# Last five tiles: two taps in a row, two stores each, three rows of four of them on GpSimd, tap products earlier in tile 20

## The edit

In tiles 19 to 23 VectorE makes its first two taps in a row, then chunk b 0, the third tap, and chunks b 1 and b 2 of the same tile; in tile 19 the cell sums of the last group now stand ahead of the second tap, and total behind the third. ScalarE seeds rows "d" of the next tile between chunks b 0 and b 1, ahead of lift and hidden of the last group. Tiles 19 to 22 leave in two stores (the upper part through chunk b 0, then the rest). In tile 20 make_taps and spread_taps stand earlier in the order of TensorE. In tiles 19, 21, 22 and 23 GpSimd makes rows 0 to 2, VectorE rows 3 to 15, the chunks b begin at row 16, and the second chunk s has 6 rows instead of 7. The diagonals for tiles 20 and 23 stand ahead of the column-0 work of tiles 18 and 21. The functions for rows take the tile's number; calls changed only by that are left out.

```diff
+POOL_ROWS = 3
...
-    return 3 if k == 0 else 1
+    return 3 if k == 0 else 2 if k > TAIL else 1
...
+def shared(k):
+    return k > TAIL and k != TAIL + 2
+
+
+def rows_made(k):
+    return sum(1 for j in range(k + 1) if shared(j))
+
+
+def top_d(k):
+    return POOL_ROWS if shared(k) else 0
+
+
+def top_b(k):
+    return D_ROWS + 1 if shared(k) else D_ROWS
+
+
+def top_s(k):
+    return top_b(k) + B_CHUNKS * B_ROWS
...
+    return top_s(k) + c * S_ROWS, min(H, top_s(k) + (c + 1) * S_ROWS)
...
+            for k in range(TAIL + 1, TILES - 1):
+                sp.wait_ge(edge_out, k + 1)
+                sp.wait_ge(b_out, B_CHUNKS * k + 1)
+                sp.wait_ge(d_out, k + 1)
+                sp.wait_ge(pool_rows_out, rows_made(k))
+                store(k, 0, b_rows(k, 0)[1])
+                sp.wait_ge(b_out, B_CHUNKS * (k + 1))
+                sp.wait_ge(s_out, evictions(k, S_CHUNKS))
+                store(k, b_rows(k, 1)[0], H)
+
             k = TILES - 1
             sp.wait_ge(s_out, evictions(k, 1))
-            store(k, *s_rows(0))
+            store(k, *s_rows(k, 0))
             sp.wait_ge(edge_out, TILES)
-            sp.wait_ge(b_out, B_CHUNKS * k + 2)
+            sp.wait_ge(b_out, B_CHUNKS * k + 1)
             sp.wait_ge(d_out, TILES)
-            store(k, 0, b_rows(1)[1])
+            sp.wait_ge(pool_rows_out, rows_made(k))
+            store(k, 0, b_rows(k, 0)[1])
+            sp.wait_ge(b_out, B_CHUNKS * TILES)
+            store(k, b_rows(k, 1)[0], b_rows(k, 2)[1])
             sp.wait_ge(s_out, evictions(k, S_CHUNKS))
-            store(k, *s_rows(1))
-            sp.wait_ge(b_out, B_CHUNKS * TILES)
-            store(k, *b_rows(2))
+            store(k, *s_rows(k, 1))
...
+            def share(k, which, slot):
+
+                rows, cols, ocols = window(0, POOL_ROWS, which)
+                to = shares[:, slot, :].rearrange("p (r c) -> p r c", c=W)[:, :, ocols]
+                n = W - 1
+                eng.tensor_tensor(to, grid(k)[:, rows, cols],
+                                  weight(k, which).rearrange("p (r c) -> p r c", r=1).broadcast_to([P, POOL_ROWS, n]),
+                                  ALU.mult).then_inc(shares_done, 1)
+
+            def add_share(k, which, slot, done):
+
+                ocols = window(0, POOL_ROWS, which)[2]
+                part = shares[:, slot, :].rearrange("p (r c) -> p r c", c=W)[:, :, ocols]
+                to = result(k)[:, 0:POOL_ROWS, ocols]
+                eng.tensor_tensor(to, to, part, ALU.add).then_inc(done, 1)
+
+            def pool_rows(k):
+
+                turn = rows_made(k) - 1
+                to = leaving(k)[:, 0:POOL_ROWS * W]
+                eng.tensor_tensor(to, above_rows(k, 0, POOL_ROWS), weight(k, UP).broadcast_to([P, POOL_ROWS * W]),
+                                  ALU.mult).then_inc(pool_rows_sum, 1)
+                share(k, LEFT_UP, 0)
+                share(k, RIGHT_UP, 1)
+                share(k, LEFT, 2)
+                pool.wait_ge(pool_rows_sum, 4 * turn + 1)
+                eng.tensor_tensor(to, to, bias[:, k % PER:k % PER + 1].broadcast_to([P, POOL_ROWS * W]),
+                                  ALU.add).then_inc(pool_rows_sum, 1)
+                pool.wait_ge(pool_rows_sum, 4 * turn + 2)
+                pool.wait_ge(shares_done, 3 * turn + 3)
+                add_share(k, LEFT_UP, 0, pool_rows_sum)
+                pool.wait_ge(pool_rows_sum, 4 * turn + 3)
+                add_share(k, RIGHT_UP, 1, pool_rows_sum)
+                pool.wait_ge(pool_rows_sum, 4 * turn + 4)
+                add_share(k, LEFT, 2, pool_rows_out)
...
-                n = TOP_S
+                n = top_s(k)
+                if t == 0 and k >= TAIL:
+                    diagonals(k + 2)
...
+                    if top > 0:
+                        pool_rows(k)
...
-                if t == 0:
+                if t == 0 and k < TAIL:
...
-                if k > 1:
+                if 1 < k <= TAIL + 1:
                     finish_b(k - 1, 2)
                 tap(k, LEFT_UP).then_inc(tap0_done, 1)
                 if k == 0:
                     sum_ahead(AHEAD - 1)
+                if k > TAIL:
+                    if k == TAIL + 1:
+                        sum_ahead(TILES - 1)
+                        weigh_cells(LAST)
+                    if t == 2 and ahead:
+                        gained_step(g + 1)
+                    tap(k, RIGHT_UP).then_inc(tap2_done, 1)
+                    if t == 2 and ahead:
+                        coef_steps(g + 1)
+                    finish_b(k, 0)
+                    tap(k, LEFT).then_inc(d_out, 1)
+                    if t == 1 and ahead:
+                        total_step(g + 1)
+                    finish_b(k, 1)
+                    finish_b(k, 2)
+                    continue
...
-                if k == TAIL + 1:
-                    sum_ahead(TILES - 1)
-                    weigh_cells(LAST)
...
-            finish_b(TILES - 1, 2)
...
                     seed_b(k + 1, 0)
+                    if k > TAIL:
+                        seed_d(k + 1)
                     if t == 1 and g + 1 == LAST:
                         lift_relu(g + 1)
                     seed_b(k + 1, 1)
                     if t == 1 and g + 1 == LAST:
                         hidden_relu(g + 1)
-                    seed_d(k + 1)
+                    if k <= TAIL:
+                        seed_d(k + 1)
                 if t == 1 and g + 1 < LAST:
                     hidden_relu(g + 1)
...
                 begin_b(k, 0)
+                if t == 2 and g + 1 == LAST:
+                    make_taps(g + 1)
                 begin_s(k, 0)
                 add_s(k, 0, LEFT_UP)
                 if k == 0:
                     pe.wait_ge(diag_done, TAPS)
                 end_b(k, 0)
                 add_s(k, 0, RIGHT_UP)
-                if t == 2 and ahead:
+                if t == 2 and g + 1 < LAST:
                     make_taps(g + 1)
+                if t == 2 and g + 1 == LAST:
+                    spread_taps(g + 1)
                 begin_b(k, 1)
                 end_s(k, 0)
                 begin_s(k, 1)
                 end_b(k, 1)
                 if t == 1 and g + 1 < LAST:
                     mix(g + 1)
-                if t == 2 and ahead:
+                if t == 2 and g + 1 < LAST:
                     spread_taps(g + 1)
                 add_s(k, 1, LEFT_UP)
```

More of the change, by code:

```diff
@@ L38 @@
 S_CHUNKS = 2
-TOP_B = D_ROWS
-TOP_S = TOP_B + B_CHUNKS * B_ROWS
 BANK_G, BANK_B, BANK_D, BANK_S = 0, 2, 5, 7
@@ L107, in stores, with b_rows, s_rows @@
 def stores(k):
-    return 3 if k == 0 else 1
+    return 3 if k == 0 else 2 if k > TAIL else 1
 def landed(k):
     return 16 * sum(stores(j) for j in range(k % OUT_BUFS, k, OUT_BUFS))
+def shared(k):
[8 more added lines that the diff above has]
+    return top_b(k) + B_CHUNKS * B_ROWS
 def evictions(k, c):
     return 2 * (S_CHUNKS * k + c)
[L119 to L124, removed]
+def b_rows(k, c):
+    return top_b(k) + c * B_ROWS, top_b(k) + (c + 1) * B_ROWS
+def s_rows(k, c):
+    return top_s(k) + c * S_ROWS, min(H, top_s(k) + (c + 1) * S_ROWS)
 def build(nc, x, early, narrow, wide, out):
@@ L165, in build @@
         edges = sb("edges", [P, 2, 2, H])
+        shares = sb("shares", [P, TAPS - 1, POOL_ROWS * W])
         expo = sb("expo", [P, 1])
@@ L213, in acc_b, with acc_s, acc_d @@
             return banks[:, BANK_B + c, 0:B_ROWS * W]
[L215 to L220, removed]
+        def acc_s(k, c):
+            first, end = s_rows(k, c)
+            return banks[:, BANK_G + c, 0:(end - first) * W]
+        def acc_d(k):
+            return banks[:, BANK_D:BANK_S, :].rearrange("p b f -> p (b f)")[:, D_EDGE + top_d(k) * W:D_EDGE + top_b(k) * W]
         gate_out = banks[:, BANK_G:BANK_B, :].rearrange("p b f -> p (b f)")[:, BANK - GATE_HALF:BANK + GATE_HALF]
@@ L333, in build @@
         edge_begun = sem("edge_begun")
+        shares_done = sem("shares_done")
+        pool_rows_sum = sem("pool_rows_sum")
+        pool_rows_out = sem("pool_rows_out")
         edge_out = sem("edge_out")
@@ L361, in _ @@
             sp.wait_ge(b_out, 2)
-            store(0, b_rows(0)[0], b_rows(1)[1])
-            for k in range(TILES - 1):
+            store(0, b_rows(0, 0)[0], b_rows(0, 1)[1])
+            for k in range(TAIL + 1):
                 sp.wait_ge(conv_s, S_CHUNKS * (k + 1))
@@ L371, in _ @@
                 if k == 0:
-                    store(k, 0, TOP_B)
-                    store(k, b_rows(2)[0], H)
+                    store(k, 0, top_b(k))
+                    store(k, b_rows(k, 2)[0], H)
                 else:
                     store(k)
+            for k in range(TAIL + 1, TILES - 1):
[7 more added lines that the diff above has]
+                store(k, b_rows(k, 1)[0], H)
             k = TILES - 1
             sp.wait_ge(s_out, evictions(k, 1))
-            store(k, *s_rows(0))
+            store(k, *s_rows(k, 0))
             sp.wait_ge(edge_out, TILES)
```

(52 more changed lines are left out.)

## The program it belongs to

```python
def reference(x, ...):                      # x: (32, 96, 56, 56) float32
    # channel attention
    g = relu(bn(einsum('nchw,oc->nohw', x, wg1))).mean((2, 3))
    xg0 = (relu(tanh(g @ wg2.T + bg2)) + beta)[0]      # of image 0: chooses one DCT basis for each channel
    filt = ...                                         # (96, 7, 7)
    xp = x.reshape(n, c, 7, 8, 7, 8).mean(axis=(3, 5)) # 49 cells
    y = relu(bn((xp * filt).sum((2, 3)) @ w1d[:, :, 1].T + b1d))
    x = x * y[:, :, None, None] + x
    # a depthwise 3x3 convolution whose weights depend on the image
    t = relu(bn(x.mean(axis=(2, 3)) @ w1.T))
    wt = (t @ w2.T + b2) * MASK                        # 4 taps live: three above, one to the left
    return depthwise_conv3x3(x, wt) + bias
```

## The kernel as it stood

| | before |
|---|---|
| time, median of 3 runs | 199.06 us |
| the profiled execution: its time / its span | 199.37 us / 197.6 us |
| mean granted clock of TensorE | 0.983 |
| TensorE busy (products) | 184.4 us (93%) |
| VectorE busy | 167.5 us (85%) |
| ScalarE busy | 151.5 us (77%) |
| GpSimd busy | 132.4 us (67%) |
| DMA, mean over the span | 401 GB/s |

### Profiler output for the unedited kernel

One profiled execution on the slowest core, in us unless ns is written; L12 is line 12 of the kernel. 1 busy time (PEld: TensorE's weight loads), 2 busy tenths in 40 slices (PEclk: granted clock), 3 DMA queues, 4 the chain that ended last, 5 costly groups with the idle time before them and its releaser, 6 DMA issues.

```text
span 197.6 us, 4470 instructions
## 1 busy us (share of the span) xinstructions
PE 184.4 (93%) x1678; PEld 102.9 (52%) x1678; DVE 167.5 (85%) x265; ACT 151.5 (77%) x254; POOL 132.4 (67%) x113
## 2 busy tenths in 40 slices
PE   7899999989999999999999999999999989999950
PEld 3457865644645564456545654565356435565520
DVE  1338859999999989998999899989879899889970
ACT  3021017597999989998999899989997987899960
POOL 0063009999499979997999799899686896081000
PEclk9999996999999999999999999999999999999996
DMA  5999999999999999999999999999999999977887
GB/s 172 359 427 411 430 427 426 424 421 406 330 378 434 434 420 427 425 431 427 427 429 423 422 432 433 427 427 424 428 427 423 427 433 419 427 300 328 333 335 315
DMA packets 8821, 79.26 MB, mean 401 GB/s; under 512 B 1088, under 2 KB 1728, under 8 KB 2912
## 3 DMA queue, kind: packets, MB, share of 16 engines
q1 hardware_dynamic: 8352, 78.69, 95.9%
q10 hardware_dynamic: 448, 0.29, 0.5%
HBM read 40.44 MB, written 38.54 MB: 400 GB/s over the span
## 4 chain that ended last, share of the span: by engine, by line
PE 45%; DVE 19%; DMA 13%; issue 9%; ACT 7%; POOL 3%; ACTq 1%; DVEq 0%; POOLq 0%; SPq 0%
PE banks L915 17%; PE banks L924 14%; DMA xin<-x 10%; DVE banks L654 4%; DVE xout L668 4%; ACT banks L746 4%; PE banks L830 3%; DMA wide_sb<-wide 2%; PE banks L856 2%; ACT xout L779 2%; POOL halves L406 2%; PE banks L899 2%; PE banks L823 2%; DVE stats L536 2%; PE banks L906 2%
## 5 line engine op out<-in xcount | busy, mean ns | idle before, releaser
L924 PE MATMUL banks<-xin,diag 64*64 64x385 f32 (+1 forms) x768 | 134.7, 493 | 1.5 <-ACT xin L779 0.9
L915 PE MATMUL banks<-xin,diag 64*64 64x495 f32 x576 | 131.1, 587 | 1.9 <-ACT banks L746 1.7
L406 POOL TENSOR_TENSOR halves<-xin 128x1568 f32<-128x1568 f32 (+1 forms) x22 | 73.9, 3360 | 21.0 <-DMA xin<-x 21.0
L746 ACT ACTIVATE banks<-xin,wide_sb,coef 128x504 f32<-128x504 f32 x95 | 76.5, 830 | 7.3 <-DVE coef L588 4.3
L924 PEld LDWEIGHTS banks<-xin,diag 64*64 64x64 f32 x768 | 49.9, 133 | 38.2 <-issue 20.5
L654 DVE SCALAR_TENSOR_TENSOR banks<-xin,coef,banks 128x825 f32<-128x825 f32 x48 | 51.7, 1077 | 3.3 <-ACT banks L746 3.2
L915 PEld LDWEIGHTS banks<-xin,diag 64*64 64x64 f32 x576 | 37.4, 133 | 15.0 <-issue 9.0
L779 ACT ACTIVATE xout<-banks,wide_sb 64x392 f32<-64x392 f32 x72 | 42.0, 583 | 3.0 <-PE banks L924 1.2
L668 DVE SCALAR_TENSOR_TENSOR xout<-xin,coef,banks 128x495 f32<-128x495 f32 x54 | 39.1, 724 | 1.8 <-PE banks L915 1.8
L411 POOL TENSOR_TENSOR halves<-halves 128x784 f32<-128x784 f32 x18 | 33.3, 1850 | 1.3
L424 POOL TENSOR_TENSOR diag<-wide_sb,coef 128x256 f32<-128x256 f32 x23 | 14.0, 621 | 11.5 <-DVE coef L588 11.5
(11 more groups left out here) (85 smaller groups left out, 130.0 us busy)
## 6 DMA issues: line engine op xcount, KB each, us to landing
xin<-x SPq DMA_DIRECT2D x23, 1568.0 KB, 17.1
out<-xout SPq DMA_DIRECT2D x17, 1568.0 KB, 19.1
out<-xin SPq DMA_DIRECT2D x5, 1568.0 KB, 7.8
xout<-x SPq DMA_DIRECT2D x3, 392.0 KB, 4.7
xin<-x SPq DMA_DIRECT2D x1, 1120.0 KB, 15.0
out<-xin SPq DMA_DIRECT2D x1, 924.0 KB, 4.9
out<-xout SPq DMA_DIRECT2D x1, 644.0 KB, 10.5
out<-xout SPq DMA_DIRECT2D x1, 504.0 KB, 7.8
```

The source lines that it names most:

```text
L406: eng.tensor_tensor(halves[:, j % 2, first:end, :], cells[:, :, 0, :], cells[:, :, 1, :], ALU.add).then_inc(once_folded, 1)
L746: return sca.activation(acc, above_rows(k, first, end), ACT.Identity, bias=bias[:, k % PER:k % PER + 1], scale=weight(k, UP))
L915: ins = mm(to[own], diag[own, k % DIAGS, which, :], grid(k)[own, irows, cols], start=False, stop=(which == RIGHT_UP), skip_group_check=True)
L924: ins = mm(to[other], diag[own, k % DIAGS, which, :], grid(k)[own, irows, cols], start=(which == UP), stop=(which == LEFT), skip_group_che ...
```

## A guess before measuring

ScalarE as much as TensorE paces tiles 21 to 23, then the last stores bound the end. Products about 1.7 us later against 1.8 us less data: near zero, a small gain left, 198.9 us; range 197.6 to 200.3.

## On the chip

Change in run time: +3.1%.

| | before | after |
|---|---|---|
| time, median | 199.23 us (199.05 to 202.29, 6 runs) | 205.17 us (204.31 to 206.87, 6 runs) |
| ratio, 95% interval | | 1.031 (1.0268 to 1.0352) |
| the profiled execution: time / span | 199.37 / 197.6 us | 204.65 / 202.8 us |
| mean granted clock of TensorE | 0.983 | 0.959 |
| start of ScalarE's last eviction (tile 23) | 190.65 us | 196.32 us |

The account below looks back on a forecast made before the run.

Parts of the forecast that it names:

- The chain waits in tile 19, behind seeds and taps: Tile 19, last group: lift done near 168.2 us, hidden near 170.0 instead of 167.9; TensorE stands about 1.5 us.
- The end of TensorE's products comes 1.7 us later: After the late chain, TensorE's products end about 1.7 us later than before, less the 0.6 us already counted.
- The way to the other side: TensorE's stalls, nearly 4 us, lower its granted clock, or GpSimd's rows run late: 200.4 us; slower 0.32.
- The moved tap products: Tile 20: TensorE stands again ahead of the tap products, which moved up; no separate size given.
- Shorter rounds of ScalarE, 0.19 us each: Shared tiles: ScalarE's smaller big seed and eviction pair save about 0.19 us a round, 0.6 us over three rounds.
- Two stores a tile give 1.8 us at the end: 700 KB of tile 22 leave about 4 us earlier; 2.4 MB instead of 3.1 MB remain, about 1.8 us less.
- GpSimd just keeps pace: GpSimd, with seven more small operations of about 0.45 us, just keeps pace with VectorE's third tap.

## Looking back

### Why the prediction was wrong

The main cause of the measured outcome: in tile 19 the last group's chain of small steps (lift on ScalarE, total on VectorE, hidden on ScalarE, with products of TensorE between them) stands too late. Lift stands behind two seeds of 504 and 840 columns, the first of which waits for a chunk that VectorE now finishes 3.4 us later (166.59 instead of 163.15 us); total follows lift at once; hidden stands behind one more chunk and seed. TensorE stands for total from 167.03 to 169.16 us, its granted clock then falls to 0.50 until 176.1 us, and the last eviction starts 5.7 us later (196.32 instead of 190.65). With only lift, total and hidden moved ahead inside the new order the kernel took 199.64 us instead of 205.17, against 199.41 before; with the new orders alone put on the kernel before it took 206.26.

The forecast was 198.9 us, in a range of 197.6 to 200.3; the time was 205.17. Point by point:

- *The chain waits in tile 19, behind seeds and taps.* Right in kind and nearly in size. It said that lift would be done near 168.2 and hidden near 170.0; they were done at 168.9 and 170.9. The wait of TensorE ahead of hide was put at 1.5 us; it was 2.1. The further wait that was foreseen ahead of the tap products did not show as a standstill of TensorE: four chunk products, at half speed, lasted until 171.23 us, and only the weight loads stood, for 1.55 us.
- *The end of TensorE's products comes 1.7 us later.* This is the step that failed. The sum priced the waits at full clock only. The last eviction came 5.7 us later, and the fall of the clock is about half of the loss: with the same late chain, but the waits filled with products of zeros, the clock stayed at 1.00 and the kernel took 201.82 us, 3.35 us less by the medians (2.6 us by the fastest runs, 2.1 us by the profiled executions from the start of tile 19 on). What is left over the kernel before, some 2.4 us (3.0 us by those profiled executions), is the late chain itself at full clock, with what the fill added by starting the tap products 0.85 instead of 0.22 us after hidden.
- *The way to the other side.* The prediction named the fall of the clock, as the strongest way to a slower kernel, but gave it only 200.4 us. It had itself counted nearly 4 us of standstill, and still left the lower clock out of its sum, without working out its price: the 6.8 us at half speed that were measured are 3.4 us of lost work, and its own sum with them, 198.9 + 3.4 = 202.3 us, would have lain beyond its range. Nor is the 0.75 that it took for the clock after the last product a level: in the kernel before the clock stays at 1.00 for 3.5 us after that product and then stands at 0.50. The Trainium skill, in "TensorE: Matmul & The Clock Gate", Part 1, says that the array's clock follows how busy TensorE has been of late and is either full or half; the traces here agree, with 1.00 and 0.50 and nothing held between.
- *The moved tap products.* The prediction saw that they would wait too. They made it worse in a way that it did not name: with them back at their old places, and the chain still late, the time at half speed was 3.4 us instead of 6.8 and the kernel took 202.46 us (200.92 to 202.89).
- *Shorter rounds of ScalarE, 0.19 us each.* Right: 5.25 instead of 5.45 us.
- *Two stores a tile give 1.8 us at the end.* Wrong in size. From the last eviction to the end of the span it took 6.5 us instead of 6.95, so 0.45 us. (The 1.8 us were 700 KB at about 400 GB/s; at the 326 GB/s that its own row shows for the last 8 us they are 2.2 us.) With GpSimd's rows taken out and tile 19 in the old order it took 5.9 us, so the stores without those rows give about 1.0 us there. The upper part was to leave about 4 us ahead of the lower one, at the third tap; it left behind GpSimd's rows, at 191.8 us, 1.6 us ahead of the lower one.
- *GpSimd just keeps pace.* Wrong by 1.75 us: its rows of tile 23 end at 196.87, the third tap at 195.12. The rows take eight small operations a tile, not seven, and 4.0 us (182.67 to 186.67) instead of seven times 0.45 us. A round of GpSimd (5.1 us) is as short as that of the others, but its first cannot begin before the products of tile 20 have ended (its diagonals for tile 23, at 180.93 us, wait for them), so it stays behind. With tile 19 in the old order, the kernel took 199.42 us with GpSimd's rows and 199.09 without: with the rows the last eviction starts 1.0 us earlier, and 7.3 instead of 5.9 us pass from there to the end, so they gain nothing.

The rest of the change is worth nothing that these runs can measure once the chain is early (ratios 1.0002, 1.0023 and 0.9981 of the kernel before, all intervals with 1.0 inside). Why the last stores took as long as 7.3 us in the kernel with tile 19 in the old order is not settled: its last store landed 5.3 us after its issue, against 4.3 to 4.6 us for the last ones before, with little moving in its last microsecond.

### What to carry to other kernels

When the order of an engine is changed, follow every small instruction of a serial chain between engines that stands among the large ones: here three instructions of 0.15 to 0.35 us each, put behind operations of 0.7 to 1.1 us, cost 3%. Price a wait of TensorE twice, once as the wait and once as the work behind it at half clock until it is back at full speed, and prefer to put products that do not hang on the chain behind a wait, rather than the chain's next small products (202.46 against 205.17 us here). A piece that is given to a spare engine shortens the rounds of the others, but if its result gates a store at the end, look at when that engine can begin, not only at how long its round is.

### What the runs showed of the hardware that was not expected

- The granted clock fell to half behind a standstill of TensorE of 2.1 us, and behind one of 1.74 us (166.54 to 168.28, in the kernel with the tap products back); behind one of about 0.9 us at 162 us in the kernel before it stayed at 1.00 (0.25 busy from 162 to 163 us).
- The fall does not come at a fixed time after the last product: 2.3 us after it in the changed kernel (169.3, when products were already running again), 1.4 us in the kernel with the tap products back (167.96), 3.5 us at the end of the kernel before (about 194.1, last product at 190.6).
- The time at half speed was 6.8 us where four products of one chunk and then the eight small tap products followed the standstill, and 3.4 us where the products of two chunks ran side by side behind it. TensorE shows as busy throughout in both; why one took twice as long was not tested further.
- The head of the program, which no kernel here changes, had its own dip of the clock in some profiled executions and not in others: from 30 to 34 us it was 0.56 and 0.59 in the kernel before, 0.50 in the changed one, and 1.00 in the one with the chain ahead. The starts of tile 19 in these three lie within 0.6 us of each other (161.52, 161.60 and 161.01 us).
- With products of zeros in the waits the clock stayed up: 1.00 from 168 to 178 us in the kernel with the filled waits.
